# Weighted sums of an attention step: one piece between the two pairs of scores instead of two halves

### Which function is being tuned?

```python
def attn_a(x):                                  # first attention, all keys
    q, k, v = heads(x @ qkv_w.T + qkv_b)        # 16 heads of 8
    scores = einsum('bhid,bhjd->bhij', q, k) / sqrt(8) + alibi_bias
    out = einsum('bhij,bhjd->bhid', softmax(scores), v)
    return merge(out) @ out_w.T + out_b

def attn_b(x):                                  # second attention, causal
    scores = einsum('bhqd,bhkd->bhqk', q, k) * scale
    att = softmax(where(causal, scores, -inf))
    return merge(einsum('bhqk,bhkd->bhqd', att, v)) @ Wc

x = x + attn_a(layernorm(x)); x = x + ffn(layernorm(x))
x = x + attn_b(layernorm(x)); x = x + ffn(layernorm(x))
```

### What does the change do?

The weighted sums of a step are issued as four matmuls over all of the step's columns, in one place: after the first pair of the next step's scores and the first part of the side work, ahead of the second pair. Before, the first half of the columns stood there, and the second half behind the second pair and the rest of the side work. The signal that a step's weighted sums are done comes with that one piece.

```diff
--- before.py
+++ after.py
@@ -785,28 +785,21 @@
                                                for e in range(2)], block):
                         mm.then_inc(a.score_full, 1)
 
-            def weighted(t, part):
-
-
+            def weighted(t):
                 u, s = divmod(t, ns)
                 qc, kb, lo = a.steps[s]
                 b, g = divmod(u, G)
-                if kb == 0 and part == 1:
-                    return
-                cols = slice(lo, CH) if kb == 0 else (slice(lo, (lo + CH) // 2), slice((lo + CH) // 2, CH))[part]
-                if part == 0 and kb == 0 and 2 * u + qc > 0:
+                if kb == 0 and 2 * u + qc > 0:
                     pe.wait_ge(a.ot_free, 2 * u + qc)
-                if part == 0:
-                    pe.wait_ge(a.exp_done, 4 * t + 4)
+                pe.wait_ge(a.exp_done, 4 * t + 4)
                 last = s + 1 == ns or a.steps[s + 1][0] != qc
                 for h in range(HG):
                     e, pair = divmod(h, 2)
-                    mm = pe.matmul(PS[32 * h:32 * h + VW, OT_BANK, cols],
+                    mm = pe.matmul(PS[32 * h:32 * h + VW, OT_BANK, lo:CH],
                                    V[:, b, kb, (g * HG + h) * VW:(g * HG + h + 1) * VW],
-                                   PR[:, t % 2, 2 * pair + e, cols],
-                                   start=(kb == 0), stop=last and part == 1)
-                if kb == 0 or part == 1:
-                    mm.then_inc(a.pv_done, 1)
+                                   PR[:, t % 2, 2 * pair + e, lo:CH],
+                                   start=(kb == 0), stop=last)
+                mm.then_inc(a.pv_done, 1)
 
             def side(k, item):
                 kind, u, i = item
@@ -850,12 +843,11 @@
                     scores(t + 1, 0)
                 for x in todo[:cut]:
                     side(*x)
-                weighted(t, 0)
+                weighted(t)
                 if t + 1 < total:
                     scores(t + 1, 1)
                 for x in todo[cut:]:
                     side(*x)
-                weighted(t, 1)
             for x in a.side[total]:
                 side(*x)
```

### Where does the old version spend its time?

One profiled execution on the slowest core, in us unless ns is written; L12 is line 12 of the kernel. 1 busy time (PEld: TensorE's weight loads), 2 busy tenths in 40 slices (PEclk: granted clock), 3 DMA queues, 4 the chain that ended last, 5 costly groups with the idle time before them and its releaser, 6 DMA issues.

```text
span 1805.8 us, 37358 instructions
## 1 busy us (share of the span) xinstructions
PE 1573.1 (87%) x15868; PEld 759.3 (42%) x15868; DVE 1181.7 (65%) x1677; ACT 1020.8 (57%) x2032; POOL 248.4 (14%) x282
## 2 busy tenths in 40 slices
PE   3445799999999999999988884299999999999888
PEld 2232344444444444444435552145454554544366
DVE  3338488888888888888504774357777777776033
ACT  1300477777777777777863320056666666666543
POOL 2419982000000000000003430000000000000021
PEclk8755699999999999999998995579999999999689
DMA  8522131000000000000000112101001010000001
GB/s 158 222 101 89 54 104 42 27 25 25 25 25 25 24 25 25 25 16 2 2 1 24 69 65 96 55 6 41 32 36 41 28 40 37 32 22 3 1 18 30
DMA packets 32309, 77.42 MB, mean 43 GB/s; under 512 B 4768, under 2 KB 16304, under 8 KB 27616
## 3 DMA queue, kind: packets, MB, share of 16 engines
q1 hardware_dynamic: 29360, 65.08, 10.6%
q0 software_dynamic: 2784, 9.96, 1.8%
HBM read 55.10 MB, written 20.01 MB: 42 GB/s over the span
## 4 chain that ended last, share of the span: by engine, by line
PE 69%; DVE 10%; SPq 7%; ACT 5%; DMA 4%; issue 3%; POOL 1%; DVEq 0%; ACTq 0%; POOLq 0%
PE PS L804 23%; PE PS L778 19%; PE PS L823 11%; PE PS L760 7%; DVE MX L911 5%; ACT WORK L873 3%; PE PS L323 3%; DMA QA<-MT 2%; PE PS L836 2%; DVE WORK L590 2%; ACT OT L887 2%; DMA ks<-SPL 1%; SPq L1058 1%; SPq L951 1%; SPq L675 1%
## 5 line engine op out<-in xcount | busy, mean ns | idle before, releaser
L911 DVE TENSOR_REDUCE MX<-PS 128x2 f32<-128x1024 f32 (+1 forms) x896 | 977.5, 1109 | 343.2 <-PE PS L760 197.7
L873 ACT ACTIVATE WORK<-PS 128x512 f32<-128x512 f32 (+3 forms) x1792 | 887.1, 552 | 433.9 <-PE PS L760 319.7
L778 PE MATMUL PS<-QA,KA 50*128 50x512 f32 (+3 forms) x1792 | 484.3, 479 | 52.0 <-DMA QA<-MT 44.7
L804 PE MATMUL PS<-WORK,V 128*9 128x256 f32 (+4 forms) x6656 | 511.8, 380 | 8.2 <-ACT OT L887 4.7
L823 PE MATMUL PS<-KA,QA 50*128 50x512 f32 (+3 forms) x1792 | 423.9, 451 | 48.4 <-DVE MX L911 22.6
L778 PEld LDWEIGHTS PS<-QA,KA 50*128 50x128 f32 x1792 | 198.6, 187 | 432.4 <-ACT WORK L873 340.5
L823 PEld LDWEIGHTS PS<-KA,QA 50*128 50x128 f32 x1792 | 193.5, 198 | 88.3 <-DVE MX L911 65.6
L804 PEld LDWEIGHTS PS<-WORK,V 128*9 128x9 f32 x6656 | 99.0, 88 | 168.0 <-issue 67.2
L760 PE MATMUL PS<-MASK,HALVES 64*128 64x128 bf16 x2048 | 167.4, 230 | 0.0
L760 PE MATMUL PS<-DIST,HALVES 64*128 64x128 bf16 x2048 | 160.2, 228 | 0.0
L516 POOL TENSOR_TENSOR RS<-VE,HALF 128x4 f32<-128x4 f32 x32 | 32.5, 1015 | 749.3 <-DVE VE L583 749.3
(11 more groups left out here) (73 smaller groups left out, 717.1 us busy)
## 6 DMA issues: line engine op xcount, KB each, us to landing
QA<-qs SPq DMA_DIRECT2D x128, 128.0 KB
KA<-ks SPq DMA_DIRECT2D x64, 256.0 KB
qs<-SPL SPq DMA_DIRECT2D x16, 512.0 KB, 2.7
ks<-SPL SPq DMA_DIRECT2D x16, 512.0 KB, 3.0
WORK<-in_up_w POOLq DMA_DIRECT2D x9, 512.0 KB, 8.8
WORK<-in_down_w POOLq DMA_DIRECT2D x9, 512.0 KB, 4.1
X<-in_x SPq DMA_DIRECT2D x4, 512.0 KB, 6.7
QA<-MT SPq DMA_DIRECT2D x128, 8.0 KB, 1.9
```

What stands on the lines that cost most here:

```text
L778: mm = pe.matmul(PS[:, score_bank(n), lo:CH], KA[rows, g, pair, kb * P:(kb + 1) * P], QA[rows, g, pair, qc * CH + lo:(qc + 1) * CH], start ...
L804: mm = pe.matmul(PS[32 * h:32 * h + VW, OT_BANK, cols], V[:, b, kb, (g * HG + h) * VW:(g * HG + h + 1) * VW], PR[:, t % 2, 2 * pair + e, c ...
L873: nc.scalar.activation(PR[:, t % 2, i, lo:CH], PS[:, score_bank(n), lo:CH], ACT.Exp).then_inc(a.exp_done, 1)
L911: nc.vector.tensor_reduce(to, banks[:, :, 0:width], AX_X, ALU.max).then_inc(a.side_free, 1)
```

### How fast was the old version?

| what | value |
|---|---|
| time, median of 3 runs | 1798.2 us (1794.95 to 1800.94) |
| profiled execution | 1807.8 us, span 1805.8 us |
| TensorE matmuls busy | 1573.1 us, 87% of the span |
| VectorE busy | 1181.7 us, 65% |
| ScalarE busy | 1020.8 us, 57% |
| share of TensorE in the chain that ended last | 69% |
| 280 to 850 us (first attention): TensorE / VectorE / ScalarE busy | 565.4 / 493.1 / 434.1 of 570 us, granted clock 1.00 |
| 1290 to 1610 us (second attention): TensorE / VectorE / ScalarE busy | 312.1 / 233.1 / 210.8 of 320 us, granted clock 1.00 |

### What was expected?

TensorE was taken as the full engine, with waits on three score banks added: losses of 43 us in the first attention and 11 in the second, together 54, gave 1850 us, range 1812 to 1880, chance of slower 0.84.

### What happened to the run time?

The edit cost 6.0% of the run time.

The kernel after takes 1902.4 us (median of 4 runs, 1900.8 to 1918.0) against 1799.6 us before: 1.0596 times as long, 95% interval 1.0537 to 1.0654. The profiled execution took 1902.2 us, its span is 1900.2 us.

What follows compares the result with a forecast made beforehand.

Steps and rivals of the forecast that it cites:

- where the time is set: In both attentions TensorE is the full engine, 69% of the chain that ended last; its work's order and length set the end.
- the ring of three banks: In undivided steps, the second of the next scores waits until ScalarE empties a just-written bank; sums begin 1.84 us after scores.
- the loss of a plain step: First attention, scores without diagonal blocks: 2.81 us instead of 2.44, partly the piece's diagonal blocks; loss near 0.25 us, six a unit.
- the loss of a step with diagonal blocks: First attention, scores with diagonal blocks: extra TensorE work covers part of the wait; 0.15 us lost, eight steps a unit.
- the second attention: Narrow steps have short exponentials and some gain; estimated loss 0.7 us a unit, 11 us.
- The saving of 0.13 us a step: One piece of sums takes 0.97 us, two halves 1.10; gives back 0.13 us in 224 + 160 split steps, at most 50 us.

### Why the prediction had the direction right and half of the size

**The main cause.** The change made the kernel 5.96% slower, 1902.4 us for 1799.6, because the weighted sums no longer stand between a step's second pair of scores and the next step's first pair. With three score banks, the second score of that next pair has to wait for the exponential of a score written just before: it starts 1.18 us behind the earlier pair, where before a pair and its piece were done in 0.67 us and the work went on. The 0.51 us between, less the 0.12 us that one piece of sums takes less than two halves apart, is the loss: a step of the first attention without diagonal blocks in its scores grew from 2.55 to 2.95 us. With both halves kept and only the second one moved to the new place, a unit took 51.2 us in the first attention and 33.6 in the second, as with the change itself (51.1 and 33.5; before 46.4 and 32.8): the loss is the placement's, all of it.

**Right: where the time is set, and the mechanism.** The prediction read TensorE as the full engine, and the ring of three banks as what would stop it, from the few undivided steps that the kernel already had. Those steps did not change (3.13 to 3.12 us, and 2.82 both times), and most others took on their form. With the sums placed behind all else in the step, the same 0.35 us of idle weight loads turned up between the two pairs, and the time was 1902.3 us; with a fourth score bank it was gone, and a unit of the first attention took 47.8 us for 51.1.

**Wrong: the loss of a plain step (no diagonal blocks in its scores), forecast 0.25 us, measured 0.39 to 0.42.** The two times that the prediction took from the trace, 2.81 us for the undivided step and 2.44 for the split one, differ by 0.37, which is nearly the answer. It then took off 0.12 for a piece's diagonal blocks that only the undivided step had. But those blocks ran inside the wait and cost nothing there: after the change a step with such blocks inside the wait and one without any both take 2.82 us. Work inside a gap whose end is set by another engine must not be taken off that gap. Where the blocks stand outside the gap, both kernels pay for them, 2.55 against 2.95. In the six plain steps of each of the 16 units the prediction counted 24 us together, and 39 were lost.

**Wrong: the loss of a step with diagonal blocks, forecast 0.15 us, measured 0.35 to 0.43 in five of the eight.** The prediction held that the additional matmuls would fill part of the wait. They also lengthen it: they stand behind both scores of a pair and release both, so the exponentials start 0.66 us behind the pair (598.02 to 598.68) instead of 0.54, and the late second score holds back the first one's exponential as well. In such a step the weight load of the second score still sat idle 0.60 us, against 0.66 in a plain one. The other three steps lost less, 0.22 us with one transpose in the gap and 0.04 in each of two with four transposes there, which the prediction did not set apart. Over the 16 units, the eight steps lost 35 us where 19 were forecast.

**Nearly right by luck: the second attention.** A unit of it lost 0.75 us, where 0.7 was estimated without a sum, with narrow steps that lose little or gain (one went from 2.77 to 2.43 us) beside wide ones that lose up to 0.43. In all, the first attention lost 16 x 4.63 = 74 us where 43 were forecast, the second 12 where 11 were; of the other 8 us of the spans' difference, 3.9 lie ahead of the first weighted sums, and the rest was not looked into.

**The saving of 0.13 us a step was real, but not of the one piece.** Half a step's sums hold TensorE for 0.55 us when something else follows, the whole for 0.97 to 0.98. Two halves one behind the other took 0.98 (603.48 to 604.46). By these times, what is saved is a change from sums to scores and back, so it came with the placement.

**What stood behind the first wait.** The prediction did not see it, and it did not bind in the kernel after. With the fourth bank, and also with all side work of a step moved into the gap, a plain step stopped at 2.65 us, where the sums waited for the last exponential of the pair just before: 0.54 to the first exponential, 1.08 for two, 0.05 of hand-over, and 0.98 of sums form a loop, since the next second pair stands behind the sums. With four banks and the sums at the end of the step, plain steps took 2.28 to 2.44 us and the first attention 697.5 us from its first sums to its last, for 740.3 before the change.

The Trainium skill's page "TensorE: Matmul & The Clock Gate", sections "Single matmul latency" and "Back-to-back issue gap", gives the latency of one matmul and the gap at which matmuls follow one another as two different times. The trace here shows two times as well: a pair of scores holds TensorE for 0.34 us, and ScalarE starts on it after 0.54.

### What carries over to other kernels?

A group of matmuls that looks movable may be the filler that hides another engine's turnaround: before moving it, follow each score (or tile) through its ring of banks, and count the work that is left between its write and the instruction that needs its bank again. If the kernel already holds a few steps in the new form, their full length from start to start is the forecast; nothing that ran inside a wait is to be taken off it. Where one wait is removed, work out the next loop of dependences too, as it may stand close behind (here 2.65 us a step behind 2.82).

### What did the runs show of the hardware?

Sums on four groups of output partitions pay for each change to other matmuls, not for the number of instructions: 0.98 us for two adjacent halves, 0.97 for the whole, 1.10 for two halves apart.

The two scores of a pair, each on 50 rows of its own, run at the same time: from a pair to the sums behind its piece took 0.79 us, and from the second score alone to the sums behind the same piece 0.79 as well. A wait between the two therefore costs more than the idle time that it shows, 0.22 us of idle matmuls where a step lost 0.40.

The granted clock of the second attention fell in two runs, to 0.79 with the fourth bank and 0.85 with the side work in the gap, where the kernel after has 0.97. TensorE's matmuls waited there 63 times for 35 of 530 us, the longest wait 1.0 us, and 94 times for 52 of 520 us, the longest 1.1. Shares between 0.5 (1.2 GHz) and 1 (2.4 GHz) are a mix of the two levels. The run with four banks and the sums last kept 0.99 with 41 waits of 26 in 430 us, the longest 0.8, so the sum of the waits alone does not tell the runs apart:

```profile
1180.00:1610.00 430.00, 403.09 (x3847) 203.66 (x3842) 312.99 (x432) 297.55 (x718) 0.00 (x0) 0.99 0.08 31
```

The Trainium skill's page "TensorE: Matmul & The Clock Gate", section "What's actually happening", says that "the default state is throttled, and activity releases the throttle". The runs here do not settle what made the clock fall: with four banks TensorE was shown busy 675.91 of 770 us in the first attention and 493.56 of 530 in the second, and the clock was 0.97 in the first and 0.79 in the second.
